# Loading Wx in quarters and turning x, cond and b in four full transposes ahead of an LSTM's time loop

## The diff under test

Wx is loaded in four DMAs (two column halves for each c) instead of two. cond and b are loaded into rows 32 to 47 of the `x_lead` tile, which is now 128 rows high and zeroed from row 32 on first; x_first and x_lead are then turned in four 128x128 transposes. `xT_first` is copied out in two halves, and the first projection waits for each quarter and half by itself, for the bias and h only at its eighth piece. Pieces go in plain order and alternate between VectorE and ScalarE. x_rows is loaded ahead of Wh's first half, it is turned on TensorE after the whole projection, and VectorE scales Wh before it copies that turned block.

```diff
...
     H_AT = NC * P
-    H0_AT = NC * FIRST * N
-    B_AT = H0_AT + NC * N
+    H0_AT = FIRST * N
+    B_AT = H0_AT + N
...
         wx_piece = [sb(f"wx_piece{s}", [P, P]) for s in range(BODY)]
-        b_in = sb("b_in", [NM, P])
         bias = sb("bias", [P, NM])
         ident = sb("ident", [P, P])
-        cond_in = sb("cond_in", [N, HID])
         x_first = sb("x_first", [P, D])
-        x_lead = sb("x_lead", [LEAD * N, D])
+
+        x_lead = sb("x_lead", [P, D])
         x_rows = sb("x_rows", [P, D])
...
         first_ps = [proj_ps, *(gates_ps[:, i, :] for i in range(BANKS)), turn_ps]
-        FIRST_ORDER = (NM - 1, *range(NM - 1))
-        BY_DVE, BY_ACT = FIRST_ORDER[0:5], FIRST_ORDER[5:NM]
+        BY_DVE, BY_ACT = (0, 2, 4, 6), (1, 3, 5, 7)
...
-        wx_loaded = [sem(f"wx_loaded{c}") for c in range(NC)]
+
+        wx_loaded = [[sem(f"wx_loaded{c}{i}") for i in range(2)] for c in range(NC)]
         wh_loaded = sem("wh_loaded")
-        b_loaded = sem("b_loaded")
-        cond_loaded = sem("cond_loaded")
+        lead_set = sem("lead_set")
         x_first_loaded = sem("x_first_loaded")
...
             sp.dma_start(x_first[:, :], x_steps[0:BLOCK]).then_inc(x_first_loaded, 16)
-            sp.dma_start(b_in[:, :], b.rearrange("(m p) -> m p", p=P)).then_inc(b_loaded, 16)
-            sp.dma_start(cond_in[:, :], cond[:, :]).then_inc(cond_loaded, 16)
-            sp.wait_ge(wx_loaded[0], 16)
+            sp.wait_ge(lead_set, 2)
+            sp.dma_start(x_lead[LEAD * N:LEAD * N + N, :], cond[:, :]).then_inc(x_first_loaded, 16)
+            sp.dma_start(x_lead[LEAD * N + N:LEAD * N + N + NM, 0:P], b.rearrange("(m p) -> m p", p=P)).then_inc(x_first_loaded, 16)
+            sp.wait_ge(wx_loaded[0][1], 16)
+            sp.dma_start(x_rows[:, :], x[:, FIRST:FIRST + BLOCK, :]).then_inc(x_rows_loaded, 16)
             sp.dma_start(wh[:, 0, :], Wh[0:P, :]).then_inc(wh_loaded, 16)
-            sp.dma_start(x_rows[:, :], x[:, FIRST:FIRST + BLOCK, :]).then_inc(x_rows_loaded, 16)
             sp.wait_ge(edges_set, 2)
...
             for c in range(NC):
-                pool.wait_ge(wx_loaded[c], 16)
+                for i in range(2):
+                    pool.wait_ge(wx_loaded[c][i], 16)
             for t in range(T):
...
         def _(act):
-            act.dma_start(x_lead[:, :], x_steps[BLOCK:FIRST]).then_inc(x_first_loaded, 16)
-            for c in range(NC):
-                act.dma_start(wx[:, c, :], Wx[P * c:P * (c + 1), :]).then_inc(wx_loaded[c], 16)
+            act.dma_start(x_lead[0:LEAD * N, :], x_steps[BLOCK:FIRST]).then_inc(x_first_loaded, 16)
+            for c in range(NC):
+                for i in range(2):
+                    at = 2 * HID * i
+                    act.dma_start(wx[:, c, at:at + 2 * HID], Wx[P * c:P * (c + 1), at:at + 2 * HID]).then_inc(wx_loaded[c][i], 16)
             act.dma_start(wh[:, 1, :], Wh[P:2 * P, :]).then_inc(wh_loaded, 16)
...
                 at = N * PLACE[q, c]
-                act.wait_ge(piece_done, FIRST_ORDER.index(m) + 1)
+                act.wait_ge(piece_done, m + 1)
                 nc.scalar.activation(xproj_first[:, :, at:at + N],
...
+            for p in (LEAD * N, P // 2):
+                nc.vector.memset(x_lead[p:2 * p, :], 0.0).then_inc(lead_set, 1)
             nc.vector.memset(states[:, :], 0.0).then_inc(zeros_set, 1)
...
             dve.wait_ge(x_turned, 1)
-            nc.vector.tensor_copy(xT_first[:, :, :].rearrange("p c r -> p (c r)"), turn_ps[:, 0:H0_AT]
-                                  ).then_inc(xT_first_set, 1)
+            for c in range(NC):
+                nc.vector.tensor_copy(xT_first[:, c, :], turn_ps[:, 2 * P * c:2 * P * c + FIRST * N]).then_inc(xT_first_set, 1)
             nc.vector.tensor_scalar(bias[:, 0:NC * G], turn_ps[:, B_AT:B_AT + NC * G], GAIN[I], None, ALU.mult
...
             for c in range(NC):
-                nc.vector.tensor_scalar(h[:, c, place(-1), :], turn_ps[:, H0_AT + N * c:H0_AT + N * (c + 1)], 1.0, None,
+                nc.vector.tensor_scalar(h[:, c, place(-1), :], turn_ps[:, 2 * P * c + H0_AT:2 * P * c + H0_AT + N], 1.0, None,
                                         ALU.mult).then_inc(h_ready[c], 1)
+            dve.wait_ge(bias_set, 2)
+            dve.wait_ge(zeros_set, 10)
+            dve.wait_ge(pads_set, 3)
+            for m in BY_DVE:
+                copy_proj(m + 1, m, xproj_first, first_ps[m][:, 0:FIRST * N]).then_inc(xproj_ready, NC)
+            dve.wait_ge(wh_loaded, 16 * NC)
+            nc.vector.tensor_scalar(wh[:, :, G * HID:4 * HID], wh[:, :, G * HID:4 * HID], 2.0, None, ALU.mult
+                                    ).then_inc(wh_scaled, 1)
             dve.wait_ge(x_turned, 2)
...
                                   ).then_inc(xT_set, 1)
-            dve.wait_ge(bias_set, 2)
-            dve.wait_ge(zeros_set, 10)
-            dve.wait_ge(pads_set, 3)
-            for m in BY_DVE:
-                copy_proj(FIRST_ORDER.index(m) + 1, m, xproj_first, first_ps[m][:, 0:FIRST * N]).then_inc(xproj_ready, NC)
             dve.wait_ge(xT_set, 1)
...
             dve.wait_ge(zeros_set, 11)
-            dve.wait_ge(wh_loaded, 16 * NC)
-            nc.vector.tensor_scalar(wh[:, :, G * HID:4 * HID], wh[:, :, G * HID:4 * HID], 2.0, None, ALU.mult
-                                    ).then_inc(wh_scaled, 1)
...
             warm_up(6)
-            pe.wait_ge(x_first_loaded, 32)
-            for c in range(NC):
-                at = FIRST * N * c
-                nc.tensor.transpose(turn_ps[:, at:at + P], x_first[:, P * c:P * (c + 1)], ident[:, :])
-                nc.tensor.transpose(turn_ps[:, at + P:at + FIRST * N], x_lead[:, P * c:P * (c + 1)],
-                                    ident[0:LEAD * N, 0:LEAD * N])
-            pe.wait_ge(cond_loaded, 16)
-            for c in range(NC):
-                nc.tensor.transpose(turn_ps[:, H0_AT + N * c:H0_AT + N * (c + 1)], cond_in[:, P * c:P * (c + 1)],
-                                    ident[0:N, 0:N])
-            pe.wait_ge(b_loaded, 16)
-            nc.tensor.transpose(turn_ps[:, B_AT:B_AT + NM], b_in[:, :], ident[0:NM, 0:NM]).then_inc(x_turned, 1)
+            pe.wait_ge(x_first_loaded, 64)
+            for c in range(NC):
+                for i, tile in enumerate((x_first, x_lead)):
+                    at = P * (2 * c + i)
+                    last = nc.tensor.transpose(turn_ps[:, at:at + P], tile[:, P * c:P * (c + 1)], ident[:, :])
+            last.then_inc(x_turned, 1)
             warm_up(2)
-            pe.wait_ge(xT_first_set, 1)
-            pe.wait_ge(bias_set, 2)
-            for c in range(NC):
-                pe.wait_ge(h_ready[c], 1)
-
-            for c in range(NC):
-                pe.wait_ge(wx_loaded[c], 16)
-                for m in FIRST_ORDER:
+
+            for c in range(NC):
+                pe.wait_ge(xT_first_set, c + 1)
+                for m in range(NM):
+                    if m % (NM // 2) == 0:
+                        pe.wait_ge(wx_loaded[c][m // (NM // 2)], 16)
+                    if c == 0 and m == NM - 1:
+
+                        pe.wait_ge(xT_first_set, NC)
+                        pe.wait_ge(bias_set, 2)
+                        for half in range(NC):
+                            pe.wait_ge(h_ready[half], 1)
                     last = nc.tensor.matmul(first_ps[m][:, 0:FIRST * N], wx[:, c, P * m:P * (m + 1)], xT_first[:, c, :],
...
                         last.then_inc(piece_done, 1)
-                    if c == NC - 1 and m == NM - 1:
-                        pe.wait_ge(x_rows_loaded, 16)
-                        turn_x()
             pe.wait_ge(xproj_ready, BLOCK)
+            pe.wait_ge(x_rows_loaded, 16)
+            turn_x()
             pe.wait_ge(wh_scaled, 1)
...
```

More of the change, by code:

```diff
@@ L502, in _ @@
             warm_up(6)
-            pe.wait_ge(x_first_loaded, 32)
+            pe.wait_ge(x_first_loaded, 64)
             for c in range(NC):
-                at = FIRST * N * c
-                nc.tensor.transpose(turn_ps[:, at:at + P], x_first[:, P * c:P * (c + 1)], ident[:, :])
-                nc.tensor.transpose(turn_ps[:, at + P:at + FIRST * N], x_lead[:, P * c:P * (c + 1)],
-                                    ident[0:LEAD * N, 0:LEAD * N])
-            pe.wait_ge(cond_loaded, 16)
-            for c in range(NC):
-                nc.tensor.transpose(turn_ps[:, H0_AT + N * c:H0_AT + N * (c + 1)], cond_in[:, P * c:P * (c + 1)],
-                                    ident[0:N, 0:N])
-            pe.wait_ge(b_loaded, 16)
-            nc.tensor.transpose(turn_ps[:, B_AT:B_AT + NM], b_in[:, :], ident[0:NM, 0:NM]).then_inc(x_turned, 1)
-            warm_up(2)
-            pe.wait_ge(xT_first_set, 1)
-            pe.wait_ge(bias_set, 2)
-            for c in range(NC):
-                pe.wait_ge(h_ready[c], 1)
-            for c in range(NC):
-                pe.wait_ge(wx_loaded[c], 16)
-                for m in FIRST_ORDER:
+                for i, tile in enumerate((x_first, x_lead)):
```

(7 more changed lines are left out.)

## The program it belongs to

```
xW = einsum('ntd,dk->ntk', x, Wx) + b          # x (8,256,256), Wx (256,1024), float32
def step(carry, xw_t):
    prev_h, prev_c = carry
    a = xw_t + prev_h @ Wh                     # Wh (256,1024)
    i, f, o = sigmoid(a[:, :H]), sigmoid(a[:, H:2*H]), sigmoid(a[:, 2*H:3*H])
    g = tanh(a[:, 3*H:])
    next_c = f * prev_c + i * g                # c0 = 0
    next_h = o * tanh(next_c)
    return (next_h, next_c), next_h
hs = scan(step, (cond, c0), over t)
out = x + swapaxes(hs, 0, 1)
```

## The kernel as it stood

| | before |
|---|---|
| median of 3 runs | 486.88 us (486.2 to 487.56) |
| the profiled execution's own time | 486.52 us |
| its span | 484.4 us |
| PE busy | 471.4 us, 97% |
| DVE busy / ACT busy | 318.8 us / 332.0 us |
| first matmul of the loop (L460) starts | 15.47 us |
| TensorE's granted clock from 8 to 11 us | 0.50 |

### Its profile

One profiled execution on the slowest core, in us unless ns is written; L12 is line 12 of the kernel. 1 busy time (PEld: TensorE's weight loads), 2 busy tenths in 40 slices (PEclk: granted clock), 3 DMA queues, 4 the chain that ended last, 5 costly groups with the idle time before them and its releaser, 6 DMA issues.

```text
span 484.4 us, 73427 instructions
## 1 busy us (share of the span) xinstructions
PE 471.4 (97%) x33339; PEld 409.9 (85%) x33339; DVE 318.8 (66%) x1734; ACT 332.0 (69%) x2565; POOL 129.2 (27%) x666
## 2 busy tenths in 40 slices
PE   7799999999999999999999999999999999999995
PEld 6688888888888888888888888888888888888884
DVE  1576766666666676766667666666766667676664
ACT  1576777777777777777777777776777777777674
POOL 5122222232222222222222222222222222222221
PEclk8999999999999999999999999999999999999999
DMA  6000010000000000000000000000000000000000
GB/s 200 9 10 13 11 16 14 10 10 10 9 12 9 10 10 11 9 10 10 11 10 10 11 8 10 10 10 11 10 10 9 10 9 8 11 0 10 11 5 15
DMA packets 41182, 7.16 MB, mean 15 GB/s; under 512 B 40124, under 2 KB 40620, under 8 KB 41132
## 3 DMA queue, kind: packets, MB, share of 16 engines
q1 hardware_dynamic: 40612, 5.07, 6.7%
q10 hardware_dynamic: 520, 1.66, 1.0%
HBM read 4.60 MB, written 2.10 MB: 14 GB/s over the span
## 4 chain that ended last, share of the span: by engine, by line
PE 90%; ACT 3%; DVE 2%; DMA 2%; issue 1%; POOL 0%; ACTq 0%; SPq 0%; POOLq 0%; DVEq 0%
PE gates_ps L460 69%; PE proj_ps L493 21%; DMA wx<-in_L_cond_Wx_dram 1%; DMA x_rows<-in_x_dram 1%; ACT tanh_c L308 1%; ACT f_gate L296 1%; DVE scan L377 1%; DVE h L389 1%; DVE states L381 1%; ACT scan L300 0%; ACT o_gate L304 0%; ACTq L276 0%; PE gates_ps L524 0%; ACT gates_ps L289 0%; ACT xproj_first L319 0%
## 5 line engine op out<-in xcount | busy, mean ns | idle before, releaser
L460 PEld LDWEIGHTS gates_ps<-h,wh 128*32 128x32 f32 x32768 | 323.5, 109 | 53.0 <-DVE h L389 49.7
L460 PE MATMUL gates_ps<-h,wh 128*32 128x32 f32 (+1 forms) x32768 | 352.1, 193 | 4.2 <-issue 1.5
L296 ACT ACTIVATE f_gate<-gates_ps 128x8 f32<-128x8 f32 x512 | 91.0, 178 | 130.3 <-PE gates_ps L460 130.3
L493 PE MATMUL proj_ps<-xT,wx_piece 128*128 128x128 f32 x512 | 125.0, 326 | 0.7 <-POOL signal L269 0.5
L263 POOL COPY wx_piece<-wx 128x128 f32<-128x128 f32 x256 | 78.1, 305 | 137.2 <-DVE h L389 136.3
L377 DVE TENSOR_TENSOR scan<-f_gate,states 128x8 f32<-128x8 f32 x256 | 45.7, 178 | 95.8 <-ACT f_gate L296 95.8
L300 ACT ACTIVATE scan<-gates_ps 128x16 f32<-128x16 f32 x512 | 99.0, 193 | 3.6 <-PE gates_ps L460 0.2
L389 DVE TENSOR_TENSOR h<-o_gate,tanh_c 128x8 f32<-128x8 f32 x512 | 85.9, 168 | 23.7 <-ACT o_gate L304 0.2
L289 ACT COPY gates_ps<-xproj 128x48 f32<-128x48 f32 x472 | 96.9, 205 | 0.0
L246 POOL COPY hist<-h 128x16 f32<-128x16 f32 x244 | 41.7, 201 | 197.0 <-DVE h L389 196.7
L493 PEld LDWEIGHTS proj_ps<-xT,wx_piece 128*128 128x128 f32 x512 | 76.1, 188 | 12.1 <-POOL signal L269 1.0
(11 more groups left out here) (52 smaller groups left out, 58.4 us busy)
## 6 DMA issues: line engine op xcount, KB each, us to landing
rows<-in_x_dram SPq DMA_DIRECT2D x240, 8.0 KB, 1.7
out_dram<-rows SPq DMA_DIRECT2D x240, 8.0 KB
wx<-in_L_cond_Wx_dram ACTq DMA_DIRECT2D x2, 512.0 KB, 5.3
wh<-in_L_cond_Wh_dram ACTq DMA_DIRECT2D x1, 512.0 KB, 6.5
wh<-in_L_cond_Wh_dram SPq DMA_DIRECT2D x1, 512.0 KB, 4.6
rows<-in_x_dram SPq DMA_DIRECT2D x16, 2.0 KB
out_dram<-rows SPq DMA_DIRECT2D x16, 2.0 KB
rows<-in_x_dram SPq DMA_DIRECT2D x16, 6.0 KB
```

The lines of the kernel that those rows point to most:

```text
L296: nc.scalar.activation(f_gate[:, c:c + 1, :], preact(t, 2 * c, 1), ACT.Sigmoid).then_inc(f_ready[c], 1)
L460: last = nc.tensor.matmul(gates_ps[U * a:U * (a + 1), bank, at:at + N * (z1 - z0)], wh[:, c, col:col + U], h[:, c, z0:z1, :].rearrange("p ...
L493: last = nc.tensor.matmul(proj_ps[:, 0:P], wx_piece[s][:, :], xT[:, :, c, :], start=(c == 0), stop=(c == NC - 1), skip_group_check=True)
```

## On the chip

Faster: a run takes 0.54% less time than it did.

The kernel after takes 484.99 us (median of 6 runs, 483.62 to 485.72) against 487.18 us for the kernel before in the same measurement. The ratio is 0.9946, with a 95% interval of 0.9925 to 0.9966: 0.5% faster, clear of noise. A second measurement of the same pair (10 and 15 runs) gave 484.57 against 486.62 us, ratio 0.9950 (0.9935 to 0.9965). The ratios are estimated from all runs and are not the quotients of the medians beside them; here they put the gain at 2.6 and 2.4 us, where the medians differ by 2.2 and 2.05 us.

What follows compares the result with a forecast made beforehand. The prediction took the loop's start to be bound by the wait for Wx and slow clock, then by Wh; both chains came to about 13.0 us, 2.4 us less: 486.9 - 2.4 = 484.5 us, between 483.2 and 486.2 us.

Steps and rivals of the forecast that it cites:

- A gain of 2.4 us, 484.5 us: Whole kernel: loop starts 2.4 us earlier, 486.9 - 2.4 = 484.5 us; faster by over 0.3% given 0.75.
- the wait for Wx and the slow clock: Ahead of the loop: TensorE idle until 7.25 us, then first eight projection pieces at half speed, taken as what is saved.
- TensorE idles until the first half of Wx lands ... then the clock falls: Before the first projection: idle until 7.25 us though xT_first is copied by 5.97 us, then clock 0.50 between 8 and 9 us.
- the first eight: First projection, kernel before: the first eight pieces run at half speed; at full speed a piece takes 0.30 us.
- a turn that could be hidden or cost 0.4 us: Ahead of the loop: turning x_rows later is hidden behind Wh or costs 0.4 us at most.
- The projection starts at 5.9 us and ends between 10.5 and 12.2 us: First projection: with quarters and xT_first in halves, start about 5.9 us, end 10.5 to 12.2 us instead of 14.24 us.
- Wh then sets the start, at about 13.0 us: Loop start: Wh's landing, x_rows ahead of it, plus 0.43 us scaling and the hand-over give about 13.0 us.
- 0.4 us added for x_rows: Wh's SyncE half: an estimated 0.4 us later than 11.7 us because x_rows is issued ahead of it.
- The loop's first microseconds at half clock, as the way to lose it all: Loop start: Wh lands late, TensorE idles, the clock falls; costs 2 to 3 us and gives 487.2 us.

## Review

### Why the prediction was right in its number, and wrong in what bounded the kernel

The main cause of the measured 2.2 us is that the turn of x_rows left the middle of the first projection. In the kernel before, x_rows was issued behind half of Wh, landed at 11.85 us, and held up the turn and seven of the sixteen pieces behind it. The kernel before with only that part of the change (x_rows loaded first, turned behind the projection, Wh scaled before the copy of xT) started the loop at 13.82 us instead of 15.47 us and took 485.79 us against 486.60 us. That is 1.65 us of the 1.87 us by which the whole change moved the start. In time it is 0.8 us by the medians and 1.75 us by the ratio of 0.9964, of 2.2 and 2.6 us for the whole change. The quarters of Wx, the full transposes and the early start of the projection (the early part) took, without the late turn, 489.06 us, slower than before.

- **A gain of 2.4 us, 484.5 us.** Measured were 2.2 us (484.99 against 487.18), and 2.05 us in the second measurement. The size and the range held, in part by luck. The prediction took the new start from absolute times, Wh's landing above all, and the change happened to take x_rows out of the projection too. The same reasoning on the wait for Wx and the slow clock, applied to the quarters, transposes and early start without the late turn, gives a gain of about 2 us, and that kernel was 2.46 us slower than the kernel before.
- **"TensorE idles until the first half of Wx lands ... then the clock falls", as what the change saves.** This is the step that failed. Both are in the trace, but neither set the end. With the quarters, the full transposes and the early start alone, the nine pieces ahead of the turn of x_rows were done at 9.1 us instead of 11.6 us, and TensorE then stood still for 3.27 us until x_rows was in. Even the two executions of that kernel with the highest clock had spans of 484.4 and 484.5 us, no shorter than the kernel before (484.4 us in its profile). In the kernel before the nine pieces (two at full speed and seven at half, not "the first eight" at half) were done 0.3 us before x_rows landed, so a faster clock could only lengthen that wait. The chain of waits had the 4.31 us of the x_rows load on it, and the prediction spoke of x_rows only as a turn that could be hidden or cost 0.4 us. What the clock alone is worth was not isolated: with two more warm-up products in the kernel before, its column read 1.00, but the first half of the projection still ended at 11.0 us.
- **The projection starts at 5.9 us and ends between 10.5 and 12.2 us.** It ran from 5.99 to 11.31 us in one profile and from 5.77 to 10.35 us in the other. Right, but of the 1.26 us between 7.25 and 5.99 us only a part can be put down to the quarters: the first half of Wx, still loaded whole, landed at 7.12 us in the profile before, at 6.57 us with the late turn alone and at 6.32 us with two more warm-up products. The early start pays only once x_rows is out of its way.
- **Wh then sets the start, at about 13.0 us.** Right in kind. Wh was put at 12.1 us and landed at 12.93 us in one profile and 12.24 us in the other; the loop started at 13.60 and 12.91 us. The term that was mis-sized is the landing: 4.6 us from issue was carried over from the trace before, with 0.4 us added for x_rows, and it took 5.8 and 5.2 us with x_rows in front of it (5.1 us with Wh issued first again). The other terms hid a part of this: 12.1 us and 0.43 us of scaling leave some 0.5 us to 13.0 us for the hand-over, which took 0.21 us in both profiles.
- **The loop's first microseconds at half clock, as the way to lose it all.** It did happen, in both profiled executions of the changed kernel and in that of the late turn alone, and went with about 1.3 us where two executions of nearly the same program could be compared, not the 2 to 3 us given. The kernel before loses time in the same way in part of its executions: in the second measurement its spans have a median of 484.0 us in the 7 executions with a mean granted clock of 0.997 or more and 485.4 us in the other 8, the changed kernel's 481.4 us (3) and 482.7 us (7). So it is a cost on both sides, and it did not eat the gain.

How much the early part adds on top of the late turn is not settled. The ratios of 0.9950 with both and 0.9964 with the late turn alone differ by about 0.7 us, and their intervals overlap; the medians leave 2.05 us against 0.8 us. In executions with a mean granted clock of 0.997 or more the late turn alone has spans of 482.3 us (5) against 483.9 us (13) before, 1.6 us less, and in the others 484.0 us (5) against 485.45 us (18), while the whole change was 2.6 and 2.7 us less in the second measurement, on another chip. The profiles show loop starts of 13.60 and 12.91 us with both and 13.82 us with the late turn alone, all behind Wh. When Wx lands late, as in the profile before, the projection would end by about 13.4 us instead of 11.3 (11.0 us plus eight pieces of 0.30), and then it, not Wh, would set the start; that the early part guards against this was argued, not shown.

### What to carry to other kernels

Before a wait at the head of a stage is priced as a gain, look in the chain of waits for the next load that the same engine needs further in; here a block needed only later stood in the middle of the projection and absorbed everything gained ahead of it. Take such a piece out of the chain first, since starting earlier against a fixed wait only lengthens the idle time, and TensorE's clock may fall in it: a wait of 3.27 us and the half clock behind it turned a part that should have been neutral into a loss (489.06 against 486.60 us). And price the last landing among several loads as a range, not from one load's latency in the old trace: over eight profiled executions, in which the same loads were asked for at the head of the kernel, the later of x_rows and Wh's SyncE half landed between 11.8 and 13.15 us.

### What the runs showed of the hardware that was not expected

- Swapping two loads on one queue moved each of them (Wh landed at 12.24 us as the second and at 11.4 us as the first), but not the time at which both were in: 12.24 us with Wh last, 12.18 us with x_rows last, while the other half of Wh came in through ScalarE's queue. The Trainium skill, in DMA: Bandwidth & Descriptors, section "Issuing engines are not separate DMA queues", says that such transfers run on the same 16 DMA engines and interleave whichever engine starts them; the trace agrees, with a DMA share of 0.93 to 1.03 from 8 to 11 us in the changed kernel.
- TensorE pauses once in the middle of the loop's second step, for a reason that the profile gives as "issue". It ends a similar time after the loop's first matmul, however fast the work ahead of it ran: 3.77 us (before), 3.92 and 4.04 us (the two profiles of the changed kernel), 3.92 us (changed kernel with Wh issued first), 4.05 us (changed kernel with three products in front of the loop), 4.02 us (kernel before with x_rows loaded first and turned behind the projection), 3.38 us (kernel before with two more warm-up products), and 3.88 us with the quarters, transposes and early start alone, where all of it ran at half clock. The pause itself was 0.58 us there, against 1.52 us in the kernel before and 1.72 us with the late turn alone at full clock. So a half clock ahead of the pause cost little here. The Trainium skill, in Runtime: NRT & Kernel Launch, section "Instruction fetch mechanics", says that an engine's instructions are streamed in blocks by DMA while it executes. Each of the eight traces has one instruction packet between the loop's first matmul and the end of the pause, in the kernel before about 1.3 us after the loop's start; that the pause is a wait for instructions was not tested.
- The clock at the loop's start differs between executions of one program: mean granted clocks of 0.991 to 0.997 in the six runs of the changed kernel go with spans of 483.5 down to 481.3 us. Nor does the clock column always tell the pace: up to 10 us in the kernel before with two more warm-up products it read 1.00, and TensorE did five or six matmuls in a microsecond, as at 0.50; in the profile of the changed kernel it did five from 6 to 7 us and ten from 8 to 9 us, both at 1.00. A gain of under 2 us in the head of such a kernel needs more runs than one profile.
